# Half of two softmax sums added on GpSimd, with a new order on ScalarE and VectorE, and the second layer's weight copies moved to ScalarE's queue

**Trace summary.** One profiled execution on the slowest core, in us unless ns is written; L12 is line 12 of the kernel. 1 busy time (PEld: TensorE's weight loads), 2 busy tenths in 40 slices (PEclk: granted clock), 3 DMA queues, 4 the chain that ended last, 5 costly groups with the idle time before them and its releaser, 6 DMA issues.

```text
span 2737.3 us, 103244 instructions
## 1 busy us (share of the span) xinstructions
PE 2573.4 (94%) x42248; PEld 2053.0 (75%) x42248; DVE 2189.8 (80%) x2178; ACT 1678.2 (61%) x2240; POOL 2041.7 (75%) x1220
## 2 busy tenths in 40 slices
PE   0659999999999999999999999999999999999989
PEld 0547777777777878878888888778788888888866
DVE  1458888878888888888888888878888888888852
ACT  1436666666666666666666666666666666666641
POOL 6757888867778888877778888877777777777730
PEclk9889999999999999999999999999999999999989
DMA  3142222222222222232222222223222222222243
GB/s 94 29 129 53 58 54 58 54 72 55 57 63 72 73 70 76 69 87 73 70 72 73 72 73 72 68 63 96 69 73 69 74 66 75 66 76 66 76 119 93
DMA packets 204747, 196.78 MB, mean 72 GB/s; under 512 B 52746, under 2 KB 201706, under 8 KB 204667
## 3 DMA queue, kind: packets, MB, share of 16 engines
q1 hardware_dynamic: 197114, 186.38, 25.3%
q0 software_dynamic: 7168, 9.03, 1.8%
q10 hardware_dynamic: 384, 0.26, 0.1%
HBM read 141.22 MB, written 61.77 MB: 74 GB/s over the span
## 4 chain that ended last, share of the span: by engine, by line
PE 89%; POOL 3%; DVE 2%; DMA 2%; issue 1%; SPq 1%; ACT 1%; ACTq 0%; DVEq 0%; POOLq 0%
PE pO L898 21%; PE pF L873 19%; PE pSX L854 13%; PE pSX L921 13%; PE pF L825 7%; PE pR L909 4%; PE pSX L926 3%; PE pO L886 3%; PE pO L815 2%; DVE rec L524 2%; POOL ex L371 1%; PE pF L838 1%; PE pO L1061 1%; POOL x L416 1%; POOL x L413 1%
## 5 line engine op out<-in xcount | busy, mean ns | idle before, releaser
L685 ACT ACTIVATE ex<-pF 128x1600 f32<-128x1600 f32 x640 | 965.4, 1508 | 704.5 <-PE pF L873 704.5
L539 DVE TENSOR_TENSOR ex<-ex,pR 128x2000 f32<-128x2000 f32 x512 | 1121.5, 2231 | 115.1 <-PE pR L909 86.5
L408 POOL TENSOR_TENSOR pair<-ex 128x1600 f32<-128x1600 f32 x128 | 459.9, 3593 | 306.9 <-ACT ex L685 306.9
L873 PE MATMUL pF<-xphi,wphi 32*128 32x200 f32 x10240 | 617.3, 355 | 36.3 <-ACT ex L685 35.3
L898 PE MATMUL pO<-cw_sb,x0T 124*128 124x200 f32 (+1 forms) x3328 | 635.0, 342 | 1.3 <-ACT x0T L672 1.3
L898 PEld LDWEIGHTS pO<-cw_sb,x0T 124*128 124x128 f32 (+1 forms) x3328 | 556.6, 191 | 62.4 <-issue 60.3
L873 PEld LDWEIGHTS pF<-xphi,wphi 32*128 32x128 f32 x10240 | 418.9, 185 | 176.2 <-issue 102.0
L423 POOL TENSOR_TENSOR x<-abc 128x1600 f32<-128x1600 f32 x128 | 368.6, 2880 | 173.9 <-PE pF L825 173.8
L416 POOL TENSOR_TENSOR x<-x,abc 128x1600 f32<-128x1600 f32 x128 | 464.2, 3626 | 10.0
L921 PE MATMUL pSX<-ex,vsel 128*32 128x200 f32 x8192 | 447.7, 337 | 0.0
L524 DVE RECIPROCAL rec<-pSX 128x200 f32<-128x200 f32 x128 | 180.2, 1408 | 244.8 <-PE pSX L854 244.8
(11 more groups left out here) (102 smaller groups left out, 2346.6 us busy)
## 6 DMA issues: line engine op xcount, KB each, us to landing
rec_bc<-r_rows SPq DMA_DIRECT2D x254, 200.0 KB
c_rows<-c SPq DMA_DIRECT2D x256, 100.0 KB
u<-c_rows SPq DMA_DIRECT2D x128, 200.0 KB, 2.4
cwq<-cw_b SPq DMA_DIRECT2D x96, 195.3 KB
x_scratch<-xsum SPq DMA_DIRECT2D x126, 125.0 KB, 3.5
xq<-x_scratch SPq DMA_DIRECT2D x96, 125.0 KB
r_rows<-rec SPq DMA_DIRECT2D x127, 50.0 KB, 1.9
e_rows<-ekf SPq DMA_DIRECT2D x8, 640.0 KB, 3.9
```

What stands on the lines that cost most here:

```text
L408: pool.tensor_tensor(pair[:], ex[:, u, :, 0, :], ex[:, u, :, 1, :], ALU.add).then_inc(s["pair_made"], 1)
L539: dve.tensor_tensor(ex[:, u, b, :, :], ex[:, u, b, :, :], pR[:, b % 2, 0:KH * G].unsqueeze(1).to_broadcast([P, Q, KH * G]), ALU.mult).then ...
L685: nc.scalar.activation(ex[:, u, :, r, :], pF[:, :, 0:KH * G], ACT.Exp).then_inc(s["exp_made"], 1)
L873: ins = pe.matmul(pF[:, b, h * G:(h + 1) * G], wphi[K * b:K * b + K, u, n:n + P], xphi[K * b:K * b + K, u, h * G:(h + 1) * G], start=True, ...
```

**Starting point.**

- median of three runs: 2738.14 us
- the profiled execution's own time: 2739.15 us
- its span in the profile: 2737.3 us
- granted TensorE clock, mean: 0.986
- TensorE matmuls busy: 2573.4 us (94%)
- VectorE busy: 2189.8 us (80%)
- GpSimd busy: 2041.7 us (75%)
- ScalarE busy: 1678.2 us (61%)
- one turn in the middle: 19.67 us

**Reference program.**

```python
for wq, wk, wv, cw in params:              # two layers; res has 40, then 200 rows
    x0_wk, x0_wv, xi_wq = inputs * wk, inputs * wv, res * wq
    phi = jnp.einsum('bfk,bgk->bkfg', x0_wk, xi_wq)
    alpha = jax.nn.softmax(phi, axis=2)    # over the 40 fields f
    x = alpha * jnp.transpose(x0_wv, (0, 2, 1))[:, :, :, None]
    out = jnp.einsum('bkc,cj->bjk', x.reshape(Bb, Kk, -1), cw[0])
    outs.append(out)
    res = out
```

**Modification.** A new GpSimd step, `add_half`, adds the first 200 columns of rounds 2 and 3 into the first half of `pair`, once TensorE has read the pair of rounds 0 and 1; it is placed behind `scale_x0`. TensorE leaves out the first halves of the sums of rounds 2 and 3 and takes one half pass over `pair` (`half_of`) in the next turn, behind the sums of round 4; `sums_made` now comes from there. On VectorE the second `norm` goes behind `sum_0` and `rec_0`. On ScalarE `exp_0` goes ahead of the five rounds, and `keep_out0` ahead of round 4. `turn_cw1`, the fourteen copies, goes from SyncE's queue after turn 2 to the first instructions of ScalarE.

```diff
 gpsimd
+            def add_half(t, u):
+                pool.wait_ge(s["exp_made"], t * 5 + 4)
+                pool.wait_ge(s["pair_read"], t + 1)
+                pool.tensor_tensor(pair[:, :, 0:G], ex[:, u, :, 2, 0:G], ex[:, u, :, 3, 0:G], ALU.add
+                                   ).then_inc(s["half_made"], 1)
...
                 if live(t + 3):
                     scale_x0(t + 3, 1 - u)
+                if live(t):
+                    add_half(t, u)
 vector
                     norm(t - 1, 1 - u, 0)
-                    norm(t - 1, 1 - u, 1)
                 if live(t + 3):
                     sum_0(t + 3, 1 - u)
                     rec_0(t + 3)
+                if live(t - 1):
+                    norm(t - 1, 1 - u, 1)
 scalar
+                if live(t + 3) and not filling:
+                    exp_0(t + 3, 1 - u)
                 for r in range(Q):
+                    if r == Q - 1 and live(t + 2):
+                        keep_out0(t + 2)
                     if live(t):
                         exp_1(t, u, r)
-                    if r == 0 and live(t + 3) and not filling:
-                        exp_0(t + 3, 1 - u)
...
-                if live(t + 2):
-                    keep_out0(t + 2)
...
+            turn_cw1()            # was: sp, after the turns up to 2
             n = F // EKF0
 tensor
-                for h in range(KH):
+                for h in range(1 if r in (2, 3) else 0, KH):
                     for b in range(NB):
                         src = pair[:, b, h * G:(h + 1) * G] if r == 1 else ex[:, u, b, r, h * G:(h + 1) * G]
                         ins = pe.matmul(pS[K * b:K * b + K, :], sel[:, h, :], src,
-                                        start=(r == 2 and h == 0), stop=(r == Q - 1 and h == KH - 1),
-                                        skip_group_check=True)
-                if r == Q - 1:
-                    ins.then_inc(s["sums_made"], 1)
+                                        start=(r == 2), stop=False, skip_group_check=True)
+                if r == 1:
+                    ins.then_inc(s["pair_read"], 1)
+
+            def half_of(t):
+                pe.wait_ge(s["half_made"], t + 1)
+                for b in range(NB):
+                    ins = pe.matmul(pS[K * b:K * b + K, :], sel[:, 0, :], pair[:, b, 0:G], start=False, stop=True,
+                                    skip_group_check=True)
+                ins.then_inc(s["sums_made"], 1)
...
                     sums_of(t - 1, 1 - u, Q - 1)
+                    half_of(t - 1)
                 if live(t):
                     phi_of(t, u, 0, step)
```

More of the change, by code:

```diff
@@ L184, in cin_tower @@
             x0_turned x0T_kept out0_made out0_kept z0_made z0_kept c_made c_stored u_loaded xphi_made
-            phi_made exp_made pair_made sums_made rec_made rec_spread rec_stored rec_copied mult_made x_summed xsum_kept spilled
+            phi_made exp_made pair_made pair_read half_made sums_made rec_made rec_spread rec_stored rec_copied mult_made x_summed xsum_kept spilled
             step_loaded step_turned step_kept step_made z1_added early_loaded last_rows dense_moved
@@ L231, in _ @@
                 sp.dma_start(dst, src).then_inc(s["loaded_top"], 16)
[L233 to L245, removed]
             def store_rows(c):
@@ L337, in _ @@
                 turn(t, t % 2)
-            turn_cw1()
             sp.wait_ge(s["dense_kept"], 1)
@@ L764, in prepare, with turn_cw1 @@
                 keep_e(c)
+            def turn_cw1():
+                lo, hi = cw1_b[0:BLOCKS], cw1_b[BLOCKS:]
+                for dst, u1_, d1, src_u, d0, n in ((lo, 0, 0, 0, 0, 125), (lo, 1, 0, 1, 0, 75),
+                                                   (hi, 0, 0, 1, 75, 50), (hi, 0, 50, 2, 0, 75),
+                                                   (hi, 1, 0, 2, 75, 50), (hi, 1, 50, 3, 0, 25)):
+                    act.dma_start(dst[:, d1:d1 + n, u1_, :], cw1[:, d0:d0 + n, src_u, :]).then_inc(s["cw1_turned"], 16)
+                part = G // NB
+                for c in range(NB):
+                    for w in range(2):
+                        i = F8 * (2 * (c % 2) + w) + FJ * (c // 2)
+                        act.dma_start(cw1_b[i:i + FJ, DEEP - part:DEEP, 1, :],
+                                     cw1[FJ * c:FJ * c + FJ, 25 + part * w:25 + part * (w + 1), 3, :]
+                                     ).then_inc(s["cw1_turned"], 16)
+            turn_cw1()
             n = F // EKF0
```

**After the run.** The kernel now needs 2.4% less time.

The kernel after takes 2672.58 us (median of four runs, 2671.85 to 2672.93); before, runs of the same job gave 2738.09 us. The ratio is 0.9758, 95% interval 0.9741 to 0.9775, or 65.5 us less. The profiled span fell from 2737.3 to 2670.9 us.

The account below looks back on a forecast made before the run. Bound by TensorE's wait behind SyncE's copies at the loop's start, then by TensorE without idle time, with a second chain nearly as long. Sum: 2738 - 26 - 2 + 3 - 19 = 2694 us, within 2666 to 2714.

Parts of the forecast that it names:

- The stop after turn 2: Start of the loop: TensorE's 26.08 us stop, behind weight copies on SyncE's queue, goes, with some 2 us of slower-clock matmuls.
- The start: Kernel start: first loads and gathers share the DMA engines with the moved copies, set at 3 us lost.
- TensorE's saving: Steady state: two halves of a 0.89 us pass dropped, one half pass added, 0.44 us less per turn.
- The second chain: Steady state: exponential, pair, scaling, transposes, 0.18 us of room; TensorE waits, keeping about 0.15 us per turn, some 19 us.
- The slower case that was named: Copies delay first loads 28 us, chain grows 0.44 us less 0.15 over 125 turns: about 2772 us; slower 0.04.

**Why the prediction held in its direction and gave too little.**

The forecast was 2694 us, within 2666 to 2714; 2672.58 us was measured, 65.5 us less than before instead of 44.

**The main cause.** The copies give about 24 us, and TensorE's shorter turn about 42. With the copies on ScalarE's queue alone the kernel took 2711.76 us; with all of the change but the copies, 2693.40 us; before, 2735.49 us in the same job. The 42 us are 0.34 us per turn (19.645 to 19.305) over some 125 turns. The forecast had 25 us for the copies and 19 us for the turns: the turns gave 23 us more, the copies 1 us less.

**The stop after turn 2: right.** The forecast said that a stop of 26 us, and 2 us of matmuls at the lower clock after it, come from fourteen copies in SyncE's queue and go with them. The stretched turn of 48.49 us fell to 19.13 us, and with the copies put back it was 48.97 us. About 25.6 us of the stop are the time for which a finished result lay behind the copies in the queue, and 3.6 us its slower transfer. The change gave the copies both another queue and an earlier place; neither was run by itself, so it stays open which of the two was needed.

**The start: right in kind, 3 us forecast, 5 measured.** ScalarE's fourteen orders keep its queue until 46.86 us and SyncE's slow beside them, so TensorE starts on the dense input at 60.75 us, before at 43.86. Most of these 17 us were slack, since the last gathered rows, which are needed too, reach ScalarE at 57.52 us, before at 54.62. The first pair starts 5.1 us later. The Trainium skill, "DMA: Bandwidth & Descriptors", section "Issuing engines are not separate DMA queues", says that orders from several engines run on the same 16 DMA engines and interleave, and save only the sequencer's time to order. The Trainium skill calls that time usually small beside the transfer. The trace agrees that ordering time is what there is to gain, but here it was not small: the copies took 27.9 us of SyncE's queue in the loop.

**TensorE's saving: mis-sized.** The forecast was 0.44 us less per turn: two halves of a pass of sums go, one half comes, and a half was priced at half of 0.89 us. That is a pass's displayed duration; the next matmul starts 0.70 us after it, and 0.37 us after a half pass (1288.42 to 1288.79 in the kernel after). Rows of the kernel before; the pass ahead of the first one starts at 1330.10, and the last two are the sums of round 4 and the first phi:

```profile
1330.80 0.86 PE L921 MATMUL pSX<-ex,vsel 128*32 128x200 f32 x16
...
1338.87 0.86 PE L854 MATMUL pSX<-ex,sel 128*32 128x200 f32 x16
1339.66 0.96 PE L873 MATMUL pF<-xphi,wphi 32*128 32x200 f32 x16
```

Two halves go, 0.66 us, and one comes, 0.34 us: from the sums of round 4 to phi it was 0.79 us before and is 1.13 after (1296.52 to 1297.65). That leaves 0.32 us by rows, and 0.34 in the measured turn. The Trainium skill, "Perfetto Trace Analysis", section "Tensor Engine Instruction (MATMUL, LD_WEIGHTS)", says that the profiler computes a matmul's end by a model. The trace agrees: rows overlap the starts of those that follow, so start to start is the price.

**The second chain: rightly seen, wrongly sized, and this is the step that failed.** The forecast was that the chain of exponential, pair, scaling and transposes would bind, that TensorE would wait in it and keep only 0.15 us per turn, 19 us in all. TensorE keeps everything and does not wait. Three links of the chain changed. From the transposing matmuls to the first phi it was 3.43 us before and is 3.77 after: the half pass, +0.34, forecast at 0.44. From the start of phi of round 1 to the start of its exponential, 1.52 to 1.03 us: -0.49, as forecast. From the pair to the second scaling, 6.59 to 6.51 us: -0.08, a link that the forecast left out. There the first scaling started 0.08 us after VectorE's reciprocal (1328.90 + 0.40 us), which now ends 1.6 us ahead of it. Rows of the kernel before:

```profile
1328.90 0.40 DVE L517 RECIPROCAL rec<-sum 128x40 f32<-128x40 f32 x1
...
1329.38 2.88 POOL L413 TENSOR_TENSOR x<-x,rec 128x1600 f32<-128x1600 f32 x1
...
1336.23 1.61 PE L825 MATMUL pF<-cst,x 128*124 128x128 f32 x13
```

So the chain itself shrank by 0.23 us, where the forecast had 0.05. The rest of TensorE's gain came out of the room between the scaling's end and the transposing matmuls, 0.27 to 0.18 us. This step takes some 0.14 us where TensorE does wait for the scaling (with VectorE's old order put back, 1324.11 to 1324.25), not the 0.06 us of the forecast. So about 0.04 us of room is left: TensorE's work sets the turn, but only just, and a further relief of TensorE alone should give almost nothing. That last point was not run.

**That the chain is real.** With ScalarE's and VectorE's old order and everything else of the change the kernel took 2740.23 us, 19.90 us per turn, and from 300 to 2550 us TensorE waited 48.2 us for the scaling, in 109 waits, against 2.2 us in one. With the exponential of x0 alone put back it was 2729.92 us, with VectorE's order alone put back 2740.72 us. With the new order and no half addition it was 2712.52 us, the same as with the copies alone; the scaling then ended 0.84 us ahead of the transposing matmuls, in the kernel before some 0.24, room that nothing used. So the half addition needs both pieces of the new order, and the order is worth nothing without it. The moved copy of out0 was not run by itself, so its part stays open.

**The slower case that was named** was 2772 us (its terms add up to 2774): copies that cost the start all of their 28 us, and a chain that grows by the half pass with no return. The second half of it is what the old orders gave: 0.25 us more per turn than before, 0.29 forecast. The first did not happen.

**What to carry to other kernels.**

When the busiest engine is relieved, walk the next-longest ring of dependences once around, link by link and start to start, with what the change adds to it: a gain of 0.34 us per turn was a loss of 0.25 with the same work in another order on two engines that were not the busiest (ScalarE 64%, VectorE 82%). Price a matmul by the start of the next one, not by its displayed length. And a big batch of DMA orders in a queue that feeds a loop is better placed ahead of the loop, on an engine that mostly waits there; here that gave 29 us and cost 5.

**What the runs showed that was not expected.**

Two orders that act on two ways into the same step do not add up. The scaling of x0 needs the pair to be done on GpSimd and the reciprocal from VectorE. ScalarE's old order costs 0.485 us per turn (19.79 against 19.305), VectorE's old order 0.59 us, and both together also 0.59 us: an earlier pair is worth nothing while the scaling waits for the reciprocal.

DMA orders from several queues at once slowed each other here. The same fourteen copies kept SyncE's queue for 27.9 us in the loop and ScalarE's for 46.1 us at the start, beside SyncE's first loads and GpSimd's gathers; and beside the copies SyncE's order of the first layer's last weights took 21.88 us, before 14.04 us.
